# A two-layer spectral convolution on one core: the SBUF ring moved by 384 bytes, the first output's rows computed without a break, three output buffers in place of two

### What does this kernel compute?

```python
# layer 0: a 3x3 filter with taps computed from the input, plus two gains
lf = tanh(batchnorm(x.mean((2, 3)) @ conv_w.T))             # 9 taps for each of 8 groups
low = sum(reflect_pad_patches(x) * lf)                      # per channel, over 9 taps
x = (low * (inside_all + 1) - inside_all * gap) * lamb_l + x * (lamb_h + 1)
# layer 1: Hartley transform, 20x20 modes mixed over channels, back, blur, mask
x_ht = dht_2d(x)
out_ht[:, :, :20, :20] = compl_mul2d(x_ht[:, :, :20, :20], w1)
y = gaussian_smoothing_4d(dht_2d(out_ht) / (H * W))         # radius 4, over all 4 axes
return y * (abs(fftfreq(W)) <= 0.25)                        # 66 of the 128 columns are kept
```

### What does the change do?

An unused tensor of 96 floats per partition (384 bytes) is allocated ahead of the ring, so that the ring begins at a multiple of 512 bytes. In the first image all six chunks of rows come ahead of the next image's columns, on TensorE, ScalarE and VectorE alike. The outputs go round three buffers in place of two, and the memset of the masked columns covers all three.

```diff
         RING = 3
+
+        sb("spacer", [128, 96])
         x_ring = sb("x_ring", [H, RING, HC, 2, H])
...
-        out_done = [sem(f"out_done{i}") for i in range(2)]
+        out_done = [sem(f"out_done{i}") for i in range(RING)]
...
             for n in range(N):
-                u = n % 2
+                u = n % RING
...
-            for u in range(2):
-                sp.wait_ge(out_done[u], 48 * (N // 2))
+            for u in range(RING):
+                sp.wait_ge(out_done[u], 48 * len(range(u, N, RING)))
...
                 if n == 0:
                     to_rows(0, 0, 0)
                     turn(1)
+                    to_rows(0, 0, 1)
                     await_modes(1)
                 else:
                     to_rows(n, n % 2, 0, next_columns=n + 1 < N)
...
                 if n + 2 < N:
                     turn(n + 2)
-                to_rows(n, n % 2, 1)
+                if n:
+                    to_rows(n, n % 2, 1)
...
             # ScalarE; VectorE alike, with chunks (1,) and (3, 5)
             def rows_step(n, chunks):
...
-                if n >= 2 and chunks[0] < 3:
-                    act.wait_ge(out_done[n % 2], n // 2 * 48)
+                if n >= RING and chunks[0] < 3:
+                    act.wait_ge(out_done[n % RING], n // RING * 48)
                 for k in chunks:
                     act.wait_ge(f_done, n * 6 + k + 1)
-                    place_rows(nc.scalar.copy, k, n % 2).then_inc(rows_act, 1)
+                    place_rows(nc.scalar.copy, k, n % RING).then_inc(rows_act, 1)
...
                 rows_step(n, (0, 2))
                 if n == 0:
                     modes_step(1, 1)
+                    rows_step(0, (4,))
...
-                rows_step(n, (4,))
+                if n:
+                    rows_step(n, (4,))
...
-            nc.gpsimd.memset(view(rows[:, 0, 0, 0, HALF:HALF + 1], (H, 2 * C), (1, H - 2 * HALF)), 0.0).then_inc(zeroed, 1)
+            nc.gpsimd.memset(view(rows[:, 0, 0, 0, HALF:HALF + 1], (H, RING * C), (1, H - 2 * HALF)), 0.0).then_inc(zeroed, 1)
```

More of the change, by code:

```diff
@@ L822, in rows_step @@
                     dve.wait_ge(zeroed, 2)
-                if n >= 2 and chunks[0] < 3:
-                    dve.wait_ge(out_done[n % 2], n // 2 * 48)
+                if n >= RING and chunks[0] < 3:
+                    dve.wait_ge(out_done[n % RING], n // RING * 48)
                 for k in chunks:
                     dve.wait_ge(f_done, n * 6 + k + 1)
-                    place_rows(nc.vector.tensor_copy, k, n % 2).then_inc(rows_dve, 1)
+                    place_rows(nc.vector.tensor_copy, k, n % RING).then_inc(rows_dve, 1)
             for i in range(2):
@@ L841, in _ @@
                     modes_step(1, 1)
+                    rows_step(0, (3, 5))
                 if n + 1 < N:
@@ L845, in _ @@
                     modes_step(n + 2, n % 2)
-                rows_step(n, (3, 5))
+                if n:
+                    rows_step(n, (3, 5))
                 if n + 3 < N:
```

### What does the profiler show before the change?

One profiled execution on the slowest core, in us unless ns is written; L12 is line 12 of the kernel. 1 busy time (PEld: TensorE's weight loads), 2 busy tenths in 40 slices (PEclk: granted clock), 3 DMA queues, 4 the chain that ended last, 5 costly groups with the idle time before them and its releaser, 6 DMA issues.

```text
span 146.2 us, 5196 instructions
## 1 busy us (share of the span) xinstructions
PE 119.0 (81%) x2292; PEld 67.9 (46%) x2292; DVE 80.2 (55%) x170; ACT 39.5 (27%) x91; POOL 52.7 (36%) x82
## 2 busy tenths in 40 slices
PE   6564899999999999996959987794999977879500
PEld 5211253635445363644649954553566543535200
DVE  0037055969696968778780365362767646424400
ACT  3004002030211111429641123232334432323200
POOL 8991000536869699958878000000000000000000
PEclk9999599999999999999999999999999999999975
DMA  3999999999999999300000000569699999999996
GB/s 112 358 328 342 348 300 347 352 350 352 347 347 350 350 376 405 118 0 4 2 0 4 4 4 29 191 210 341 222 333 340 340 345 337 347 342 346 340 343 225
DMA packets 34839, 37.04 MB, mean 253 GB/s; under 512 B 1162, under 2 KB 34132, under 8 KB 34816
## 3 DMA queue, kind: packets, MB, share of 16 engines
q1 hardware_dynamic: 34816, 36.70, 76.7%
HBM read 19.92 MB, written 16.78 MB: 251 GB/s over the span
## 4 chain that ended last, share of the span: by engine, by line
PE 70%; issue 6%; DMA 5%; SPq 4%; DVE 4%; ACT 3%; POOL 1%; DVEq 0%
PE ps L536 20%; PE ps L376 19%; PE ps L394 9%; DMA x_ring<-x 5%; PE ps L517 5%; PE ps L471 5%; PE ps L497 4%; PE ps L420 2%; PE ps L412 2%; ACT mixin L584 2%; PE ps L424 2%; SPq L321 2%; PE ps L404 1%; SPq L330 1%; SPq L328 1%
## 5 line engine op out<-in xcount | busy, mean ns | idle before, releaser
L376 PE MATMUL ps<-x_ring,k_lt 64*64 64x512 f32 x256 | 33.6, 625 | 5.6 <-DMA x_ring<-x 5.6
L717 DVE STREAM_TRANSPOSE y_sb<-ps 128x1024 f32<-128x1024 f32 x16 | 20.0, 1250 | 22.6 <-PE ps L376 22.6
L536 PE MATMUL ps<-cols,k_inv 128*64 128x330 f32 (+1 forms) x192 | 30.2, 463 | 0.2 <-DVE cols L817 0.2
L536 PEld LDWEIGHTS ps<-cols,k_inv 128*64 128x64 f32 x192 | 13.4, 136 | 13.0 <-issue 4.6
L567 DVE COPY x_ring<-ps 128x330 f32<-128x330 f32 (+1 forms) x24 | 12.5, 522 | 9.0 <-PE ps L536 8.9
L567 ACT COPY x_ring<-ps 128x330 f32<-128x330 f32 (+1 forms) x24 | 11.1, 463 | 18.6 <-PE ps L536 15.9
L394 PEld LDWEIGHTS ps<-y_sb,k_t 64*64 64x64 f32 x512 | 14.1, 133 | 4.4 <-issue 4.3
L394 PE MATMUL ps<-y_sb,k_t 64*64 64x128 f32 x512 | 15.8, 272 | 0.0
L376 PEld LDWEIGHTS ps<-x_ring,k_lt 64*64 64x64 f32 x256 | 8.4, 137 | 13.9 <-issue 8.4
L365 PE MATMUL ps<-idle 128*128 128x256 f32 x36 | 11.0, 450 | 1.2 <-DVE idle L686 1.2
L864 POOL TENSOR_TENSOR row_prod<-data,row_coef 128x80 f32<-128x80 f32 x16 | 5.4, 357 | 17.4 <-ACT row_coef L617 17.2
(11 more groups left out here) (71 smaller groups left out, 133.4 us busy)
## 6 DMA issues: line engine op xcount, KB each, us to landing
x_ring<-x SPq DMA_DIRECT2D x32, 512.0 KB, 8.3
out<-x_ring SPq DMA_DIRECT2D x16, 640.0 KB, 5.8
out<-x_ring SPq DMA_DIRECT2D x8, 768.0 KB, 6.4
w_sb<-mix_w SPq DMA_DIRECT2D x2, 960.0 KB, 9.9
k_inv<-inv SPq DMA_DIRECT2D x1, 354.0 KB, 10.8
k_basis<-basis SPq DMA_DIRECT2D x1, 272.0 KB
k_t<-t SPq DMA_DIRECT2D x1, 256.0 KB, 7.0
k_coef<-coef SPq DMA_DIRECT2D x4, 25.4 KB
```

What stands on the lines that cost most here:

```text
L376: last = mm(ps[64 * m:64 * m + 64, 2 * hs + g, :], k_lt[64 * g:64 * g + 64, 64 * r:64 * r + 64], x_ring[64 * g:64 * g + 64, u, k:k + 4, r, ...
L536: last = mm(ps[64 * g:64 * g + 64, B_F[k % 3], 0:nt * NW], inv(O_LH + s * H + r * H // 2, (1, H // 2)), cols[:, u, 6 * g:6 * g + nt, :], s ...
L717: nc.vector.transpose(view(y_sb[:, n % 2, 0, 8 * hs, 0:1], (KINDS, 8), (KINDS * HC, 4), (1, 32)), view(ps[:, 2 * hs, 0:1], (1, 1024))).the ...
```

### How long did it take before?

| what | before |
|---|---|
| median of 3 executions | 147.54 us |
| the profiled execution, its own time | 148.01 us |
| its span in the trace | 146.2 us |
| PE, DVE, ACT, POOL busy | 119.0, 80.2, 39.5, 52.7 us |
| read from and written to HBM | 19.92 MB, 16.78 MB |
| mean DMA rate over the span | 251 GB/s |

### What was predicted before the run?

The DMA engines storing the outputs were taken to set the end. Holes of 4.3 us less 1.5 us left gave 2.8 us, or 144.7 us; weighed with possible alignment gain, to about 141.5 us, this became 143.8 us, range 141.0 to 145.7.

### What happened to the run time?

Faster: a run takes 3.4% less time than it did.

| what | before | after |
|---|---|---|
| median of 4 executions each | 147.81 us (147.45 to 150.79) | 142.93 us (141.98 to 145.19) |
| ratio, 95% interval | | 0.966 (0.955 to 0.976) |
| the profiled execution, its own time | 148.01 us | 145.19 us |
| its span | 146.2 us | 143.3 us |
| first store issued | 90.1 us | 92.3 us |

The profiled execution after the change is the longest of its four: TensorE's granted clock was at half (1.2 GHz) for some slices of the loads, so its first store is 2.2 us later than before, and the two traces are compared from the first store on. There they differ by 5.1 us, the whole of what the ratio says (0.0344 x 147.8 = 5.1 us). Ratios leave out runs in a slower state, here the longest run of each kernel, and where too few runs are left none is given.

A forecast was written before the change was run, and what follows sets the result against it.

The forecast's parts named there:

- The stores set the end, and the time moves by the DMA time won back: Output stores: DMA engines full at 341 GB/s over 104 to 144 us, so the end moves by DMA time won back.
- Closing the holes is worth 2.8 us, to 144.7 us: Stream of stores: holes of 3.0 and 1.3 us, 4.3 us together, less 1.5 us still idle, give 2.8 us.
- Output 1 comes before output 0 has drained: First stores: output 1 comes about 2 us of row work later, still before output 0, taking 6.15 us, has drained.
- The other hole, behind the first third of output 1: Second hole, 1.3 us before: shrinks, but TensorE's 2.07 us issue stall may leave some 1.5 us of DMA idle.
- The third buffer keeps later stalls off the DMA: Output buffers: a third removes the wait for output n-2 and keeps later stalls off the DMA; no separate size given.
- Alignment is uncertain, perhaps several per cent: Ring's offset: 1,024-byte runs go at 341 GB/s, long runs mostly 360 to 460; stores may gain several per cent.
- With faster stores TensorE's end at 137.3 us binds, at about 141.5 us: End of kernel: if alignment speeds the stores, TensorE's end at 137.3 us binds and time falls to about 141.5 us.

### Why was the prediction near the time, and which of its steps failed?

The main cause of the measured outcome is the DMA rate of the stores, which rose from 341 to 381 GB/s when the ring began at a multiple of 256 bytes; it is worth 2.5 to 3.3 us. Second are the holes in the stream of stores, which the order of the first output's rows made smaller, worth 1.8 to 2.6 us. The change took the time from 147.8 to 142.9 us (ratio 0.966, 0.955 to 0.976); 143.8 us had been predicted. That it came so near is in part luck: the smaller of the two causes was forecast to size, the larger one was weighed too low.

- *The stores set the end, and the time moves by the DMA time won back.* Right. From the first store to the end (the store stretch) the trace went from 56.1 to 51.0 us, which is the whole gain. The first store came no earlier.
- *Closing the holes is worth 2.8 us, to 144.7 us.* The size held. With the order and the third buffer, but the ring still 128 bytes off a multiple of 256, the ratio was 0.980 (0.973 to 0.987): 2.9 us of 147.5 us, and 2.6 us in the store stretch. It hangs on a stall of TensorE's issue (idle time with no wait in the profile) near 100 us, of 1.08 us there; without the spacer the stall was 2.50 us and the stretch only 1.2 us shorter than before.
- *Output 1 comes before output 0 has drained.* This step failed. A hole counts here by its length times the share of the full rate that is missing, and each output is stored in three DMAs. With stores at the old rate and the new order a hole of 0.5 us stood between the two, and at the new rate one of 1.1 to 1.6 us; at these rates output 0 takes 5.5 us in place of 6.15 us. The other hole, behind the first third of output 1, was put at 1.5 us and measured 1.2 us at the old rate with the stall of 1.08 us, and 2.5 us with the stall of 2.50 us.
- *The third buffer keeps later stalls off the DMA.* This step failed: with two buffers, and the rest of the change in place, the kernel took 142.53 us, with stores at 381 GB/s without a dip. The copies waited over 7 us for stores, and it cost nothing. With the old order and the ring aligned, three buffers gave a store stretch 1.3 us shorter than two, but in the trace with two TensorE lost 1.7 us to a clock of 0.50 amid the first stores, so this shows no gain of the buffer.
- *Alignment is uncertain, perhaps several per cent.* The term was weighed too low, at 0.9 us (144.7 to 143.8). A multiple of 256 bytes raises the stores from 341 to 381 GB/s, 12%. Spread over 16 engines, an engine moves one 1,024-byte run per 16 x 1,024 B / 341 GB/s = 48.0 ns before and per 43.0 ns after. Two kernels that differ by the alignment alone took 145.74 us (ring off by 128 bytes) and 142.68 us. So it is worth 3.1 us on top of the other parts, out of 5.2 us that the rate alone would give; most of the rest was lost to larger holes and a longer tail.
- *With faster stores TensorE's end at 137.3 us binds, at about 141.5 us.* The mechanism failed, though the time is near. The last rows were copied by 133.3 us (131.1 us in the aligned kernel moved by 128 bytes), and the stores ran on at the full rate for some 6.5 us, and then more slowly. TensorE had become faster too: before the change its issue stalled for 0.99, 1.70 and 1.03 us after 104 us, and in the aligned kernels no such stall is left. The DMA still set the end.

The Trainium skill, DMA: Bandwidth & Descriptors, How a descriptor splits into AXI transactions, says that a transaction must start at a multiple of 256 bytes, so a descriptor that starts between two of them spends beats of 32 bytes on bytes that it does not use. Counted by that page, as an estimate, a 1,024-byte run at 128 bytes past the boundary takes 36 beats in place of 32, or 12.5% more. The trace agrees in the rate: 381 / 341 is 1.12, and the ring at a multiple of 256 was as fast as the one at a multiple of 512. How an engine comes to it is not shown: the time of the packets per byte (DMA share over rate, 1.03 / 341 against 1.09 / 381) differs by some 6%, the rest being packets that overlap more. The loads, which write into the ring, rose alike, from 349 to 383 GB/s between 28 and 46 us; TensorE was busy for 17.86 and 18.00 of those 18 us, and the first stores came at 90.5 and 90.1 us, so they gave at most 0.4 us.

Of the parts, then: order and third buffer together give 2.6 us of the store stretch (56.1 to 53.5), alignment on top of them 2.5 us (53.5 to 51.0). The other way round, alignment with the third buffer but the old order gives 3.3 us (56.1 to 52.8), and the order on top 1.8 us (52.8 to 51.0). The spacer alone showed 2.0 us, in the execution with the lowered clock.

What stays open is the long tail of the aligned kernels. The rate falls off some 3.4 us before the end in place of some 1.5 us with the ring off the boundary, at about half the DMA share at first, which would fit some engines ending later than others; no run here shows it.

### What carries over to other kernels?

Put every SBUF tile that large DMAs of about 1 KB per run read or write at a multiple of 256 bytes; compare the rate of short runs with that of long ones in the same trace, and treat the gap as a question about the address before calling it overhead. Where stores set the end, sum the holes in their stream, and remember that a faster stream drains sooner and meets the next hole earlier. A wait of the engines that fill the buffers is worth removing only if the stream of stores shows a dip at that time. Before a dip is laid to a buffer, see what the copies waited for in it and which clock TensorE had: with the spacer alone two dips came behind matmuls at a clock of 0.50, and no copy waited for a buffer.

### What did the runs show of the hardware that was not expected?

TensorE's issue stalls beside the stream of stores were gone wherever the ring was aligned. In the chain of the kernel with the ring moved by 256 bytes (128 off a multiple of 256), after 104 us, these stand:

```profile
114.85 0.72 issue
...
120.82 1.43 issue
...
127.65 1.59 issue
```

Before the change there were three too (0.99, 1.70 and 1.03 us), and three without the spacer (0.72, 1.42 and 1.59 us). None of the five kernels with the ring at a multiple of 256 bytes shows one of 0.1 us or more after 104 us, though the DMA engines are as full (share 1.09). Why was not tested; the spacer moves every tensor behind the ring too, so it need not be the ring itself. It cost little here, since the stores set the end. A stall near 100 us, of 0.9 to 2.5 us, stands in all eight traces and feeds the second hole, behind the first third of output 1.
